# A chain of attention blocks on 8 cores: the first self-attention's projections taken before the normalisation's root is known

## The chip, the cores and the metric

The kernel runs on all 8 cores of one Trainium2 chip, each with 2 of the 16 sequences. The metric is device microseconds of the slowest core. Each core has five engines that run their own lists of instructions and meet at semaphores: TensorE (PE, its weight loads PEld), VectorE (DVE), ScalarE (ACT), GpSimd (POOL) and SyncE (SP), which only issues transfers.

## The reference

Four layers follow each other on x (16 sequences of 64 tokens, 128 features) with a context of the same shape, everything in float32. What matters here is the first self-attention, with 16 heads of 8 features:

```python
h = (x - mean) / sqrt(var + 1e-5) * ln1_g + ln1_b
q = (h @ sa_wq + sa_bq) * 8 ** -0.5
k = h @ sa_wk + sa_bk
v = h @ sa_wv + sa_bv
q, k = apply_rope(q), apply_rope(k)   # x1*cos - x2*sin, x2*cos + x1*sin on halves of a head
a = softmax(causal(q k^T)) v
x = x + a @ sa_wo + sa_bo
```

A cross-attention with rotary angles, a GELU block, a second layer (cross-attention, SiLU block), a third (cross-attention of the ten best tokens) and a fourth (self-attention, cross-attention, a mixture of 8 experts with two chosen per token) come after it. They are untouched by the change except for the places of their bias columns in a table.

## The kernel before, in words

One core holds its 128 tokens in one 128x128 tile with features on partitions, so that every stage is a handful of instructions on 128x128 tiles and the whole program is one straight list per engine, written out by hand (the blocks from line 280 on). There is no loop over tiles and no planner: an instruction runs when its engine reaches it and its semaphores are there. Weights come in through two queues, SP's (lines 281 to 298) and ScalarE's (400 to 402), in the order of first use.

The head of the program, up to the first scores, goes as follows. TensorE runs filler matmuls (`keep_warm`, line 803) until x has landed, centres x by a product with a matrix (997), and sums the squares that ScalarE takes (418) by a product with 1/128 (`variance`, 834 for the epsilon and 839 for the squares). ScalarE takes the logarithm (412) and the exponential with -0.5 (414): this is the root, one per token. VectorE multiplies centred x by gain and root (599) and adds the bias (601): the features. TensorE projects keys and queries from them, each once with the plain and once with the turned weight (halves of a head swapped; 1003 to 1007, `project_queries`), folds an output weight (883, 892), centres the context (1012), projects values (851) and puts the causal mask into the four score banks by a product of the identity with the mask (1017). VectorE casts identity and mask to bfloat16 (681, 682) once the table late_sb is there, and then rotates keys and queries in six instructions (`rope_biased`, 604 to 606): (plain + bias) x cosine, (turned + turned bias) x sine, and their sum. ScalarE (475) and GpSimd (348) spread the keys over four slots. Then the scores start (873).

Before that GpSimd builds centring matrix and identity (317), turns the query weight (320) and fills the value tiles with zeros (321). After the key spread it prepares the next attention: gain (326), two turned weights (352, 353), bias on the stream (335), and later the rotated bias of that attention (360 to 362). Each of these waits in GpSimd's list behind the ones above it.

Behind the scores an attention takes maxima (615) and shifts (621, 443), transposes (961), exponentials (451), denominators and value products (970, where the ones come from late_sb), reciprocals (645) and joins the heads. Small bias products fill gaps of TensorE's list there (892).

## Time and profile before

| | us |
|---|---|
| median of 3 runs (lowest, highest) | 91.27 (91.23, 94.04) |
| the profiled execution | 90.39 |
| its span, slowest core | 88.2 |
| spans of the 8 cores | 87.5 to 88.2 |

| engine | busy us | share of the span | instructions |
|---|---|---|---|
| PE | 78.4 | 89% | 1006 |
| DVE | 43.2 | 49% | 148 |
| ACT | 47.7 | 54% | 145 |
| POOL | 19.9 | 23% | 39 |

The span runs from a core's first to its last instruction, the profiled execution's time from the launch to the end. TensorE's 89% holds filler matmuls and overlapping ends and does not say that it bounds. A chain of waits is followed back from the last instruction; a view of it over a window follows the last instruction of that window. In a timeline neighbouring instructions of one line are merged (x8), and the time beside the start is that of the merged piece.

### The profile page before, as it was taken

What the parts mean: (1) busy time and instruction counts of PE and PEld (TensorE: products, weight loads), DVE (VectorE), ACT (ScalarE), POOL (GpSimd) and SP (SyncE); (2) the same over time, 40 slices, a digit from 0 to 9 for tenths busy, and PEclk for the clock granted to TensorE, in tenths of its full rate; (3) what the DMA queues carried; (4) which work ended last, traced back from release to release, by engine and by line L of the source; (5) the groups of instructions that cost most, each with busy time, mean ns of one, the idle gap of its engine ahead of it and who ended that gap; (6) DMA issues with size and microseconds to landing.
All of it is one profiled execution on the core that took longest, in us unless ns stands there. A gap on an engine that the chain in (4) does not pass through costs nothing.

```text
span 88.2 us, 2485 instructions; the slowest of 8 cores (87.5 to 88.2 us)
## 1 busy us (share of the span) xinstructions
PE 78.4 (89%) x1006; PEld 62.0 (70%) x1006; DVE 43.2 (49%) x148; ACT 47.7 (54%) x145; POOL 19.9 (23%) x39
## 2 busy tenths in 40 slices
PE   6997799788999998989879797999899899999980
PEld 4557568565789983758648573777467699998980
DVE  2014697646673336561397549863765255211220
ACT  0540656431736961796757232913361888885750
POOL 3270635870007037007003920002000000000000
PEclk9999999999999999999999999999999999999999
DMA  0889999999997100000000000000000000000001
GB/s 21 142 237 306 310 261 296 286 313 364 312 357 305 59 7 0 0 7 0 0 0 0 7 0 0 0 7 0 0 0 7 0 0 0 0 0 7 0 0 33
DMA packets 2907, 8.04 MB, mean 91 GB/s; under 512 B 712, under 2 KB 1616, under 8 KB 2640
## 3 DMA queue, kind: packets, MB, share of 16 engines
q1 hardware_dynamic: 2464, 7.66, 28.2%
q10 hardware_dynamic: 432, 0.23, 0.9%
q8 instruction: 8, 0.13, 0.6%
q14 instruction: 3, 0.02, 0.1%
HBM read 7.82 MB, written 0.07 MB: 89 GB/s over the span
## 4 chain that ended last, share of the span: by engine, by line
PE 63%; DVE 17%; DMA 7%; ACT 3%; issue 3%; POOL 2%; SPq 1%; DVEq 0%
PE ps_s L1119 8%; PE ps_s L961 8%; DMA late_sb<-in_late 7%; PE ps_s L970 6%; DVE row_max L615 5%; PE ps_k L1129 4%; PE ps_q L1129 4%; PE ps_s L873 3%; PE ps_k L839 2%; PE ps_s L861 2%; PE ps_x L817 2%; PE ps_x L826 2%; DVE shifted L621 2%; DVE rden L645 2%; PE ps_q L842 2%
## 5 line engine op out<-in xcount | busy, mean ns | idle before, releaser
L552 ACT ACTIVATE hid_e<-ps_s,moe_cols_sb 128x128 f32<-128x128 f32 x32 | 11.4, 367 | 3.0 <-PE ps_s L1119 1.0
L1119 PE MATMUL ps_s<-feat,moe_sb 128*128 128x128 f32 x64 | 12.0, 277 | 0.3 <-DVE feat L601 0.3
L961 PE MATMUL ps_s<-ident,shifted 128*128 128x128 f32 x48 | 9.3, 292 | 2.3 <-DVE shifted L621 2.1
L443 ACT ACTIVATE shifted<-ps_s,row_max 128x64 f32<-128x64 f32 x24 | 5.6, 315 | 9.8 <-DVE row_max L615 9.8
L615 DVE TENSOR_REDUCE row_max<-ps_s 128x4 f32<-128x256 f32 x24 | 9.0, 416 | 3.2 <-PE ps_s L873 3.2
L451 ACT ACTIVATE probs_t<-ps_s 128x256 f32<-128x256 f32 x24 | 8.7, 386 | 3.0 <-PE ps_s L961 3.0
L1119 PEld LDWEIGHTS ps_s<-feat,moe_sb 128*128 128x128 f32 x64 | 9.5, 192 | 0.6 <-DVE feat L601 0.6
L405 ACT ACT_TABLE_LOAD x6 | 7.7, 1283 | 2.2 <-issue 2.1
L645 DVE RECIPROCAL rden<-ps_s 128x64 f32<-128x64 f32 x11 | 6.1, 558 | 4.5 <-PE ps_s L970 4.4
L961 PEld LDWEIGHTS ps_s<-ident,shifted 128*128 128x128 f32 x48 | 5.2, 144 | 4.3 <-DVE shifted L621 3.1
L873 PE MATMUL ps_s<-keys,queries 32*64 32x256 f32 x96 | 6.5, 384 | 1.3 <-DVE queries L606 0.5
L803 PE MATMUL ps_s<-zeros 128*32 128x256 bf16 x37 | 6.4, 328 | 0.9 <-POOL zeros L314 0.9
L621 DVE TENSOR_TENSOR shifted<-ps_s,row_max 128x256 f32<-128x256 f32 x18 | 6.9, 413 | 0.0
L418 ACT ACTIVATE squares<-ps_x 128x128 f32<-128x128 f32 x6 | 1.7, 278 | 9.1 <-PE ps_x L826 8.0
L1129 PE MATMUL ps_q<-moe_sb,hid_e 128*128 128x128 f32 x32 | 6.3, 278 | 0.0
L1129 PE MATMUL ps_k<-moe_sb,hid_e 128*128 128x128 f32 x32 | 5.9, 280 | 0.0
L873 PEld LDWEIGHTS ps_s<-keys,queries 32*64 32x64 f32 x96 | 3.4, 131 | 3.4 <-ACT keys L475 0.8
L335 POOL TENSOR_SCALAR stream_next<-stream,cols_sb 128x128 f32<-128x128 f32 x3 | 1.8, 606 | 16.7 <-DVE stream L577 16.7
L803 PEld LDWEIGHTS ps_s<-zeros 128*32 128x32 bf16 x37 | 3.7, 112 | 2.3 <-POOL zeros L314 0.9
L970 PE MATMUL ps_s<-probs_t,late_sb 128*32 128x64 f32 x192 | 5.2, 225 | 0.0
L970 PE MATMUL ps_s<-probs_t,values 128*32 128x64 f32 x192 | 4.9, 219 | 0.0
L1129 PEld LDWEIGHTS ps_q<-moe_sb,hid_e 128*128 128x128 f32 x32 | 4.9, 192 | 0.0
(214 smaller groups left out, 149.9 us busy)
## 6 DMA issues: line engine op xcount, KB each, us to landing
moe_sb<-in_moe_w SPq DMA_DIRECT2D x2, 2048.0 KB
w_sb<-in_weights SPq DMA_DIRECT2D x4, 320.0 KB, 10.0
mlp_sb<-in_mlp_w SPq DMA_DIRECT2D x2, 512.0 KB, 9.1
w2t_sb<-in_w2t SPq DMA_DIRECT2D x1, 256.0 KB, 6.2
w_sb<-in_weights SPq DMA_DIRECT2D x1, 256.0 KB, 8.6
w_sb<-in_weights SPq DMA_DIRECT2D x1, 192.0 KB, 5.1
late_sb<-in_late SPq DMA_DIRECT2D x1, 152.0 KB, 6.0
w_sb<-in_weights ACTq DMA_DIRECT2D x1, 128.0 KB, 3.0
```

Source lines behind the costliest of these rows:

```text
L405: nc.scalar.preload_act_table_set(name)
L451: nc.scalar.activation(probs_t[:, b], both, ACT.Exp, scale=SCALE).then_inc(probs_ready, 1)
L552: nc.scalar.activation(hid_e[:, e % 2, c, :], ps_s[:, c, 0:P], ACT.Gelu, bias=moe_cols_sb[:, i:i + 1]).then_inc(expert_active, 1)
L615: v.tensor_reduce(row_max[:, b], scores[b % STRIPS], AX_X, ALU.max, negate=(b == ACT_BANK)).then_inc(row_max_ready, 1)
L621: v.tensor_tensor(shifted[:, b].rearrange("p (t k) -> p t k", t=SLOTS), scores[b % STRIPS], most, ALU.subtract).then_inc(shift_done, 1)
L645: v.reciprocal(rden[:, s], ps_s[:, s * STRIPS, 0:SEQ]).then_inc(den_inverted, 1)
L803: mm(bank[0:BLOCK_F, WARM_N:2 * WARM_N], zeros16[:, :].broadcast_to([P, BLOCK_F]), zeros16[:, :].broadcast_to([P, WARM_N]), start=True, st ...
L873: ins = mm(ps_s[h * SEQ:(h + 1) * SEQ, s * STRIPS + g, 0:SLOTS * SEQ], queries[r, s], keys[r, a, s].rearrange("p t k -> p (t k)"), start=n ...
L961: ins = nc.tensor.transpose(ps_s[:, b, at:at + HALVES * SEQ], shifted[:, b, j * BLOCK:(j + 1) * BLOCK], ident[:, :])
L970: ins = mm(ps_s[k * BLOCK_F:(k + 1) * BLOCK_F, s * STRIPS + (what is not None), 0:SEQ], cells[:, h * HALF_F:h * HALF_F + BLOCK_F], probs_t ...
L1119: mm(ps_s[:, c, 0:P], moe1_sb[:, e, c * P:(c + 1) * P], feat[:, :], start=True, stop=True).then_inc(expert_hidden, 1)
L1129: ins = mm(ps_e[e % 2][:, 0:D], hid_e[:, e % 2, c, :], moe2_sb[:, e, c, :], start=(c == 0), stop=(c == CH - 1))
```

## The change: what it does

Keys and queries are projected from x that is centred and multiplied by the gain but not yet by the root, so the four products stand before the root in TensorE's list instead of after it. The root, which is one number per token, is multiplied into the tables of cosine and sine (`rooted_angles`), and each rotation becomes one product over both halves (plain and turned, 256 wide) and one sum over three terms (`rope_first`), the third being the rotated bias. That bias now contains the normalisation's bias through the weight: four products with one column (`first_smalls`), one small add on VectorE (`first_biases`), and then a rotation, that of the keys on VectorE, that of the queries on GpSimd. GpSimd also makes the features, which only the values still need, between the query bias and the key spread, and turns the key weight, which ScalarE did. ScalarE casts identity and mask in VectorE's place, and spreads the keys before it copies the fold. The fill of zeros is cut in two. On the queues the columns table goes to SP's second place and early_sb, which now holds the mask too, to ScalarE's second. The wait for late_sb goes from VectorE's casts to TensorE's denominators. Of the fillers 8 and 6 remain of 12, 2 and 8, and the opening variance product stands before the centring. The kernel's later functions get other numbers for the same columns and semaphores; those lines are left out.

```diff
-SMALL = [("sa0", "bo"), ...
+SMALL = [("sa0", "bk"), ("sa0", "bkr"), ("sa0", "bq"), ("sa0", "bqr"), ("sa0", "bo"), ...
-for _n, _w in (("slot", SLOTS), ("cos", SEQ), ("sin", SEQ)):
+for _n, _w in (("slot", SLOTS), ("cos", SEQ), ("sin", SEQ), ("causal", SEQ)):
...
-WARM = {"start": 12, "first square": 2, "first root": 8}
+WARM = {"start": 8, "first root": 6}
...
@@ SP and ScalarE's DMA queues
             sp.dma_start(x_first[:, :], x_in).then_inc(x_loaded, 16)
-            sp.dma_start(early_sb[:, :], early).then_inc(early_loaded, 16)
+            sp.dma_start(cols_sb[:, :], cols).then_inc(cols_loaded, 16)
...
             act.dma_start(w_sb[:, 0:2, :], weights[:, 0:2, :]).then_inc(qk_loaded, 16)
-            act.dma_start(cols_sb[:, :], cols).then_inc(cols_loaded, 16)
+            act.dma_start(early_sb[:, :], early).then_inc(early_loaded, 16)
@@ GpSimd
+            zeros_first = values[:, 0:3].rearrange("p a b t f -> p (a b t f)")
+            zeros_last = values[:, 3:].rearrange("p a b t f -> p (a b t f)")
+            pool.memset(zeros_first, 0.0).then_inc(zeros_made, 1)
             pool.wait_ge(qk_loaded, 16)
-            pool.tensor_copy(as_halves(turned_weight("sa0", "q")), turned(weight("sa0", "q"))).then_inc(q_turned, 1)
-            pool.memset(values[:, :, :, :, :].rearrange("p a b t f -> p (a b t f)"), 0.0).then_inc(zeros_made, 1)
+            for which in "kq":
+                pool.tensor_copy(as_halves(turned_weight("sa0", which)), turned(weight("sa0", which))).then_inc(sa0_turned, 1)
+            pool.memset(zeros_last, 0.0).then_inc(zeros_made, 1)
+
+            pool.wait_ge(early_loaded, 16)
+            pool.wait_ge(first_biases, 1)
+            pool.wait_ge(cols_loaded, 16)
+            pool.tensor_scalar(roped_bias[:, 0], table("cos"), small("sa0", "bq"), None, ALU.mult)
+            link(pool.tensor_scalar(roped_bias[:, 1], table("sin"), small("sa0", "bqr"), None, ALU.mult))
+            pool.tensor_tensor(rope_q[:, 2], both(roped_bias[:, 0]), both(roped_bias[:, 1]), ALU.add).then_inc(query_bias_roped, 1)
...
+            pool.wait_ge(first_copied, 1)
+            pool.wait_ge(root_ready, 1)
+            pool.tensor_tensor(feat_a[:, :], centred_sb[:, :], root[:, :], ALU.mult).then_inc(pool_feat_a, 1)
+            pool.wait_ge(pool_feat_a, 1)
+            pool.tensor_scalar(feat[:, :], feat_a[:, :], col("sa0", "b"), None, ALU.add).then_inc(feat_ready, 1)
+
             pool.wait_ge(keys_roped, 1)
-            pool.tensor_tensor(keys[:, 0, :, ACT_SLOTS:SLOTS, :], spread(rope_k[:, 2] ...
+            pool.tensor_tensor(keys[:, 0, :, ACT_SLOTS:SLOTS, :], spread(rope_k[:, 3] ...
@@ ScalarE
             take_root("sa0")
-            act.wait_ge(qk_loaded, 16)
-            nc.scalar.copy(as_halves(turned_weight("sa0", "k")), turned(weight("sa0", "k"))).then_inc(k_turned, 1)
             act.wait_ge(cols_loaded, 16)
             act.wait_ge(early_loaded, 16)
-
+            act.wait_ge(ident_made, 1)
+            nc.scalar.copy(ident16[:, :], ident[:, :])
+            nc.scalar.copy(causal16[:, :], table("causal")).then_inc(mask_made, 1)
+
+            act.wait_ge(keys_roped, 1)
+            for t in range(ACT_SLOTS):
+                ins = nc.scalar.activation(keys[:, 0, :, t, :], rope_k[:, 3], ACT.Copy, scale=table("slot")[:, t:t + 1])
+            ins.then_inc(keys_act_spread, 1)
...
@@ VectorE
+            def rope_first(n, ps, parts, dst):
+
+                v.tensor_tensor(parts[:, 0:2], ps.rearrange("p (t s q) -> p t s q", t=2, s=SEQS_CORE), rooted_angles[:, :, :, :], ALU.mult).then_inc(first_products, 1)
+                dve.wait_ge(first_products, n + 1)
+                return v.tensor_reduce(dst, parts[:, 0:3].rearrange("p t s q -> p (s q) t"), AX_X, ALU.add)
...
             dve.wait_ge(cols_loaded, 16)
-            features("sa0", 1)
-            dve.wait_ge(ident_made, 1)
-            dve.wait_ge(late_loaded, 16)
-            v.tensor_copy(ident16[:, :], ident[:, :])
-            v.tensor_copy(causal16[:, :], table("causal")).then_inc(mask_made, 1)
+            dve.wait_ge(squared, 1)
+            v.tensor_scalar(centred_sb[:, :], ps_centred, col("sa0", "g"), None, ALU.mult).then_inc(first_copied, 1)
+            dve.wait_ge(first_smalls, 2)
+            first = COLS.index(("sa0", "sbk"))
+            v.tensor_tensor(small_sb[:, 0:4], ps_u[:, 0:4], cols_sb[:, first:first + 4], ALU.add).then_inc(first_biases, 1)
             dve.wait_ge(early_loaded, 16)
+            dve.wait_ge(first_biases, 1)
+            link(v.tensor_scalar(rope_k[:, 0], angles("cos"), small("sa0", "bk"), None, ALU.mult))
+            v.scalar_tensor_tensor(rope_k[:, 2], angles("sin"), small("sa0", "bkr"), rope_k[:, 0], ALU.mult, ALU.add)
+            wait_root("sa0")
+            at, width = EARLY["cos"][0], 2 * SEQ
+            v.tensor_tensor(rooted_angles[:, :, :, :], early_sb[:, at:at + width] ..., root[:, :] ..., ALU.mult).then_inc(angles_rooted, 1)
+            dve.wait_ge(angles_rooted, 1)
             dve.wait_ge(k_projected, 1)
-            rope_biased("sa0", "k", ps_k[:, P:3 * P], rope_k, rope_k[:, 2]).then_inc(keys_roped, 1)
+            rope_first(0, ps_s[:, 0, 0:2 * P], rope_k, rope_k[:, 3].rearrange("p s q -> p (s q)")).then_inc(keys_roped, 1)
             dve.wait_ge(q_projected, 1)
-            rope_biased("sa0", "q", ps_q, rope_q, queries[:, :, :]).then_inc(queries_ready, 1)
+            dve.wait_ge(query_bias_roped, 1)
+            rope_first(1, ps_q[:, 0:2 * P], rope_q, queries[:, :, :].rearrange("p s q -> p (s q)")).then_inc(queries_ready, 1)
             shift("sa0")
@@ TensorE
                 pe.wait_ge(values_ready, VALUED.index(name) + 1)
+                if name == "sa0":
+                    pe.wait_ge(late_loaded, 16)
...
             pe.wait_ge(sums_made, 1)
+            open_variance()
             pe.wait_ge(centre_made, 1)
             pe.wait_ge(x_loaded, 16)
             mm(ps_centred, centre[:, :], x_first[:, :], start=True, stop=True).then_inc(centred_ready, 1)
-            keep_warm(WARM["first square"], ps_s[:, 3])
-            variance("sa0")
+            pe.wait_ge(cols_loaded, 16)
+            pe.wait_ge(qk_loaded, 16)
+            mm(ps_u[:, 0:1], weight("sa0", "k"), col("sa0", "b"), start=True, stop=True)
+            mm(ps_u[:, 2:3], weight("sa0", "q"), col("sa0", "b"), start=True, stop=True).then_inc(first_smalls, 1)
+            close_variance("sa0")
+            pe.wait_ge(sa0_turned, 2)
+            mm(ps_u[:, 1:2], turned_weight("sa0", "k"), col("sa0", "b"), start=True, stop=True)
+            mm(ps_u[:, 3:4], turned_weight("sa0", "q"), col("sa0", "b"), start=True, stop=True).then_inc(first_smalls, 1)
+            pe.wait_ge(first_copied, 1)
+            mm(ps_s[:, 0, 0:P], weight("sa0", "k"), centred_sb[:, :], start=True, stop=True)
+            mm(ps_s[:, 0, P:2 * P], turned_weight("sa0", "k"), centred_sb[:, :], start=True, stop=True).then_inc(k_projected, 1)
+            project_queries(weight("sa0", "q"), centred_sb[:, :], turned_weight("sa0", "q"))
             keep_warm(WARM["first root"], ps_s[:, 3])
-            pe.wait_ge(qk_loaded, 16)
-            pe.wait_ge(feat_ready, 1)
-            mm(ps_k[:, P:2 * P], weight("sa0", "k"), feat[:, :], start=True, stop=True)
-            pe.wait_ge(k_turned, 1)
-            mm(ps_k[:, 2 * P:3 * P], turned_weight("sa0", "k"), feat[:, :], start=True, stop=True).then_inc(k_projected, 1)
-            pe.wait_ge(q_turned, 1)
-            project_queries(weight("sa0", "q"), feat[:, :], turned_weight("sa0", "q"))
             pe.wait_ge(w_loaded["sa0"], 16)
             fold_output("sa0", fold_b)
             fold_bias("sa0", "bo", 0).then_inc(small0_made, 1)
             pe.wait_ge(ctx_loaded, 16)
+            pe.wait_ge(first_biases, 1)
             mm(ps_u[:, 0:P], centre[:, :], ctx_sb[:, :], start=True, stop=True)
+            pe.wait_ge(feat_ready, 1)
             project_values("sa0", feat, ps_u[:, P:2 * P])
             pe.wait_ge(mask_made, 1)
+            pe.wait_ge(first_products, 1)
```

## Rows read from the trace of the kernel before

**Rows 1.** View of all cores: span, mean granted TensorE clock.

```profile
core 1: 88.2 us, clock 1.000
...
core 3: 87.5 us, clock 1.000
```

**Rows 2.** Chain of waits, core 1: start us, us, what.

```profile
1.16 0.42 SPq L282
...
2.09 6.02 DMA late_sb<-in_late
...
10.43 0.66 PE ps_s L873 x8
...
12.70 0.34 PE ps_x L892 x4
```

**Rows 3.** Chain of waits, core 3.

```profile
9.74 0.66 PE ps_s L873 x8
```

**Rows 4.** Chain of waits, core 7.

```profile
6.38 0.32 ACT root L414
...
9.42 0.38 PE ps_u L851 x8
9.80 0.54 PE ps_s L1017 x4
...
10.41 0.61 PE ps_s L873 x5
```

**Rows 5.** Timeline, TensorE of core 1: start us, busy us, engine, line, op, tiles.

```profile
0.88 2.74 PE L803 MATMUL ps_s<-zeros 128*32 128x256 bf16 x12 [0.88 <-POOL zeros L314]
...
5.54 1.06 PE L803 MATMUL ps_s<-zeros 128*32 128x256 bf16 x8
```

**Rows 6.** Timeline, TensorE of core 7.

```profile
3.55 0.80 PE L997 MATMUL ps_x<-x_first,centre 128*128 128x128 f32 x2
...
4.82 0.80 PE L834 MATMUL ps_k<-eps_col,mean_of 128*128 128x128 f32 x2
5.41 0.63 PE L839 MATMUL ps_k<-squares,mean_of 128*128 128x128 f32 x2
```

**Rows 7.** Timeline, ScalarE of core 7.

```profile
4.45 0.28 ACT L418 ACTIVATE squares<-ps_x 128x128 f32<-128x128 f32 x1 [1.05 <-PE ps_x L997]
```

**Rows 8.** DMA issues of core 7: KB, us from issue to landing.

```profile
early_sb<-in_early SPq DMA_DIRECT2D x1, 66.0 KB, 2.2
```

**Rows 9.** DMA issues of core 6.

```profile
early_sb<-in_early SPq DMA_DIRECT2D x1, 66.0 KB, 3.8
```

**Rows 10.** Timeline, VectorE of core 1.

```profile
8.70 0.34 DVE L605 SCALAR_TENSOR_TENSOR rope_k<-ps_k,cols_sb,early_sb 128x128 f32<-128x128 f32 x1
9.08 0.29 DVE L606 TENSOR_TENSOR rope_k<-rope_k 128x128 f32<-128x128 f32 x1
...
9.93 0.36 DVE L606 TENSOR_TENSOR queries<-rope_q 128x128 f32<-128x128 f32 x1
...
11.79 0.41 DVE L621 TENSOR_TENSOR shifted<-ps_s,row_max 128x256 f32<-128x256 f32 x1
...
13.84 0.15 DVE L632 TENSOR_TENSOR small_sb<-ps_x,cols_sb 128x3 f32<-128x3 f32 x1
```

**Rows 11.** Timeline, GpSimd of core 1.

```profile
9.53 0.61 POOL L348 TENSOR_TENSOR keys<-rope_k,early_sb 128x256 f32<-128x256 f32 x1 [3.51 <-DVE rope_k L606]
...
11.22 0.61 POOL L335 TENSOR_SCALAR stream_next<-x_first,small_sb 128x128 f32<-128x128 f32 x1
14.09 0.45 POOL L360 TENSOR_SCALAR roped_bias<-early_sb,small_sb 128x64 f32<-128x64 f32 x1 [2.25 <-DVE small_sb L632]
14.51 0.56 POOL L361 TENSOR_SCALAR roped_bias<-early_sb,small_sb 128x64 f32<-128x64 f32 x1
...
16.43 0.45 POOL L367 TENSOR_TENSOR ctx_hat<-ctx_centred,ctx_root 128x128 f32<-128x128 f32 x1
16.99 0.44 POOL L369 TENSOR_SCALAR ctx_feat<-ctx_hat,cols_sb 128x128 f32<-128x128 f32 x1
```

More of the change, by code:

```diff
@@ L94 @@
 _at = 0
-for _n, _w in (("causal", SEQ), ("ones", 3 * HALF_F), ("fold", SEQ), ("before", SEQ), ("before8", EXPERTS * EXPERTS)):
+for _n, _w in (("ones", 3 * HALF_F), ("fold", SEQ), ("before", SEQ), ("before8", EXPERTS * EXPERTS)):
     LATE[_n] = (_at, _w)
@@ L149, in build @@
         feat_a, feat = sb("feat_a", [P, P]), sb("feat", [P, P])
-        rope_q, rope_k = (sb(f"rope_{k}", [P, 3, SEQS_CORE, SEQ]) for k in "qk")
+        rope_q, rope_k = (sb(f"rope_{k}", [P, 4, SEQS_CORE, SEQ]) for k in "qk")
+        rooted_angles = sb("rooted_angles", [P, 2, SEQS_CORE, SEQ])
         queries_a = sb("queries_a", [P, SEQS_CORE, SEQ])
@@ L269, in slots, with both @@
             return table("slot")[:, first:SLOTS].rearrange("p (o b q) -> p o b q", o=1, q=1).broadcast_to([P, SEQS_CORE, SLOTS - first, SEQ])
+        def both(ap):
+            return ap.rearrange("p (o q) -> p o q", o=1).broadcast_to([P, SEQS_CORE, SEQ])
         def angles(name):
@@ L471, in _ @@
             nc.scalar.copy(woc_sb[:, 0, :], fold_b).then_inc(woc_act_copied, 1)
-            act.wait_ge(keys_roped, 1)
-            for t in range(ACT_SLOTS):
-                ins = nc.scalar.activation(keys[:, 0, :, t, :], rope_k[:, 2], ACT.Copy, scale=table("slot")[:, t:t + 1])
-            ins.then_inc(keys_act_spread, 1)
             place_values("sa0", ps_u[:, P:2 * P])
@@ L721, in _ @@
             shift("ca1")
-            copy_folds(3, (), (5, 1))
+            copy_folds(3, (), (9, 1))
             normalize("ca1")
@@ L744, in _ @@
                                        table("slot").rearrange("p (t k) -> p t k", k=1).broadcast_to([P, SLOTS, SEQ]), ALU.add, ALU.mult).then_inc(keys_placed, 1)
-            features("sa3", 2)
+            features("sa3", 1)
             shift("sa3")
-            copy_folds(5, ((woc_sb[:, 3, :], fold_b),), (13, 2))
+            copy_folds(5, ((woc_sb[:, 3, :], fold_b),), (17, 2))
             normalize("sa3")
@@ L760, in _ @@
             add_stream("ca3")
-            features("moe", 3)
+            features("moe", 2)
             router_b = moe_cols_sb[:, len(MOE_COLS):MOE_N]
@@ L828, in join_heads, with open_variance, close_variance @@
                     mm(ps_stream, weight(name, "o"), heads, start=True, stop=True).then_inc(stream_ready, 1)
-            def variance(name):
-                if name == "ff0":
-                    pe.wait_ge(biases_ready, 1)
+            def open_variance():
                 mm(ps_variance, mean_of[:, :], eps_col[:, :].broadcast_to([P, P]), start=True, stop=False)
+            def close_variance(name):
                 if name == "ca1":
@@ L839, in variance @@
                 mm(ps_variance, mean_of[:, :], squares[:, :], start=False, stop=True).then_inc(variance_ready, 1)
+            def variance(name):
+                if name == "ff0":
+                    pe.wait_ge(biases_ready, 1)
+                open_variance()
+                close_variance(name)
             def project_queries(w, src, w_turned=None):
@@ L994, in _ @@
             pe.wait_ge(sums_made, 1)
+            open_variance()
             pe.wait_ge(centre_made, 1)
```

23 lines of the change are left out of this document (13 added, 10 removed).

## The prediction, on record before the change was run

> **What bounds the kernel now.** I read the view of all cores first: core 1 ends last at 88.2 us, core 3 first at 87.5 [rows 1]. Then the chain of waits, core by core, up to the first score product (L873). On core 1 it hangs on one transfer: late_sb, issued at 2.09, takes 6.02 us, and the two casts of identity and mask on VectorE, and behind them all of the rotary arithmetic, queue behind it; the scores start at 10.43 [rows 2]. On core 3 they start at 9.74 [rows 3]. On core 7, where the table came in time, they start at 10.41: the chain runs from the root of the variance (6.38) through features, projections, values and mask [rows 4]. From the first score to the end it is 88.2 - 10.43 = 77.8 us on core 1 and 87.5 - 9.74 = 77.8 on core 3 [rows 1 to 3]. So the rest of the kernel moves as one block, and the change is worth what it does to the start of the scores on the slowest core. The profiled execution took 90.39 us, 2.2 more than its span; the median of the runs shown is 91.27, 0.88 above it. The sum is made against the profiled execution, and its difference is added to the median. 2% is 1.8 us, about what a measurement of this kernel tells from no change.
>
> One thing differs between the cores. The granted clock reads 1.000 [rows 1], but on core 1 the twelve filler matmuls at the start take 2.74 us (0.23 each: 256 columns near the 1.2 GHz level), eight of the same at 5.54 take 1.06 (0.13 each, near 2.4 GHz) [rows 5]. Core 1 has changed levels by 5.5; core 7 has not: there two passes of a 128-wide product still take 5.41 - 4.82 = 0.59 us [rows 6].
>
> **The change part by part, on a core like 7.**
> *Ahead of the variance.* Four start fillers fewer: a third of the 2.74, 0.91, earlier, so the opening variance product starts at 2.64 instead of standing behind the centring; with 0.59 for it, the centring product can start at 3.23 rather than 3.55 [rows 5, 6], or as before if x is not there. New between the centring and the closing variance product are two one-column products of the bias, and with them waits for the columns and the weights. Two such products take 0.34 at the full level [rows 2], so about 0.68 at half of it. 3.23 + 0.59 + 0.68 = 4.50; the squares, 4.45 + 0.28 - 3.55 = 1.18 after the centring's start [rows 6, 7], are ready at 4.41. The closing product so starts at 4.5 rather than 5.41 [rows 6], and the root comes 0.9 earlier.
>
> *The columns' landing.* The columns table now stands second on SP's queue, where early_sb stood: issued at 1.16 [rows 2], that landed 2.2 us later on core 7 and 3.8 later on core 6 [rows 8, 9] (the quickest and the slowest of eight; five took over 3.2). 28 KB instead of 66 speak for the quick end, the same place in the queue for the slow one; both ends stay in the range, 3.4 to 5.0. I take 4.3 for the worst core: from there 0.68 of small products puts the closing product at 5.0.
>
> *From there to the new biases.* Closing product 0.59, two more small products on turned weights 0.68, VectorE's add 0.15 [rows 2, 6, 10], and a hand-over of 0.04 on either side of it: the biases stand 1.5 us after the closing product starts, at 6.0 with early columns and 6.5 with mine.
>
> *VectorE's list after the biases*: cosine product 0.29, sine product and sum 0.34, angles times root 0.41, key product 0.41, key sum, query product 0.41, query sum [rows 10]. A sum of three over 384 elements is not in the trace: by the step from 0.29 at 128 to 0.41 at 256 it is 0.54, the nearest row; 0.41 if the third term is free, 0.82 if the stride doubles it. With 0.04 between dependent ones (9.04 to 9.08) that is 3.1 us, and 0.14 to TensorE (10.29 to 10.43 [rows 2, 10]): scores 3.3 after the biases.
>
> *GpSimd's list after the biases* is the one I find longer. It wakes 0.10 after VectorE's add (13.99 to 14.09), then cosine and sine of the query bias (14.09 to 15.07, 0.98), 0.11, their sum at 128 wide 0.45, and only then the features it took over from VectorE: product 0.45, 0.11, and the one-operation bias add, 0.61 [rows 10, 11]. Features stand 2.8 after the biases. Value products wait for them, the mask products stand behind those in TensorE's order: 0.14 + 0.38 + 0.54 [rows 4], so the scores start 3.9 us after the biases. The key spread, 0.61 [rows 11], follows the features and is ready 3.4 after; the keys' own sum (2.1 after) hides there. The root is not waited for: it is there before the biases' rotation is done.
>
> *Edits costed at nothing.* The projections run while VectorE rotates the biases. The mask's casts move to ScalarE, which is idle after Exp. The wait for the late table moves to the denominators, which come after 12.70, 4.6 us past its landing at 8.11 [rows 2]. Two shorter fills instead of one lie in GpSimd's idle time before the biases. The six later fillers stand ahead of a wait for weights. If these covers go, each costs its duration, under 0.6 us.
>
> *GpSimd beside VectorE.* On core 1 the query sum, both of whose inputs are in SBUF, took 0.36 instead of 0.29 beside a GpSimd product, and GpSimd's sine product 0.56 against 0.45 [rows 10, 11]; that 0.11 is in the sum already. The Trainium skill (SBUF — State Buffer, "Who interferes with whom") says that a VectorE instruction with two SBUF inputs and a GpSimd one that reads SBUF exclude each other for the whole instruction. The trace does not show that: the sum started at 9.93, inside the product of 9.53 to 10.14, and ended at 10.29. By it the sum above would be 0.7 longer, by the rows it stands.
>
> **Sum.** Early columns: 6.0 + 3.9 = 9.9, a gain of 0.5 on core 7. My columns: 6.5 + 3.9 = 10.4, against 10.43 now for the slowest. The wait for the late table goes (on core 1), and GpSimd's list is late in its place: about 91.3 us, no change.
>
> **Rivals.**
> 1. *VectorE's list sets the start*, because GpSimd's short operations cost less than rows from a later, busier stretch say, and the columns land early everywhere. For: 28 KB only, and a two-operand add of the same size takes 0.44 (16.99), not 0.61 [rows 11]. Against: every price of that list is a measured one. Scores at 6.0 + 3.3 = 9.3, 1.1 earlier: 90.2.
> 2. *The columns' landing decides, on a core still at the lower level* (the other side). The closing product stands behind two products that wait for the columns; before, nothing ahead of the root did. With 3.8 us, landing at 4.96, the closing product starts at 5.65, scores at 7.15 + 3.9 = 11.05: 0.6 later, 91.9. It decides from a landing of about 4.3 on. For: five of eight landings of that slot were past 3.2, and the slowest core counts. Against: smaller transfer; a core at the full level regains 0.7.
> 3. *The lower clock level lasts longer on some core.* Eight fillers stand before the first projection where there were 22, and one-column products with waits stand in their place. A core that is still low at the first scores pays 0.92 once more for values and mask [rows 4], and double for the 0.66 of scores [rows 2] and the products after: 1.6 to 2.2 above the forecast, 93.1. The Trainium skill (TensorE: Matmul & The Clock Gate, "What's actually happening") has the throttled state as the default that activity releases, which is the same mechanism; the trace agrees in that core 1 rose while fillers kept TensorE at work, and no run here shows it with gaps.
> 4. *VectorE and GpSimd hold each other up.* The sine sum and the angle product, both with two SBUF inputs, fall on GpSimd's cosine and sine. If each stops GpSimd for its whole length, its list grows by 0.34 + 0.41 [rows 10] less the 0.11 already in it: 91.9. Against it stands the query sum above.
> 5. *No list takes the old wait's place*: root to scores in VectorE's part alone, scores at 8.6: 89.4. Everything above speaks against it.
>
> **Chances.** Forecast (90.8 to 91.7) 0.40, rival 1 0.20, rival 2 0.24, rival 3 0.07, rival 4 0.05, rival 5 0.04. The range 90.1 to 92.4 takes in the forecast, rival 4, most of rivals 1 and 2 and both ends of the landing; rivals 3 and 5 stay out. Faster by over 2%: rival 5 and the edge of rival 1, 0.06. Slower by over 2%: rival 3 and the worst of rival 2, 0.09. Within 2%: 0.85.
>
> **What would show it.** In the chain of waits the late table is gone. GpSimd's feature add ends some 2.8 us after VectorE's small add, and the value products start on it; if the query sum is the last before the scores, rival 1 holds. The first small product starts right after the columns' landing on the slowest core (rival 2) or after the centring. Mask products of 0.9 instead of 0.54, or fillers of 0.23 after 7 us, mean rival 3. The stretch from first score to end stays 77.8; if it doesn't, the block argument is wrong, and with it all of the above.

## The result, and the profile after

The changed kernel takes 94.54 us (median of 4 runs, 94.30 to 94.92) against 91.38 for the kernel before beside it: a ratio of 1.036, 95% interval 1.031 to 1.040. It is slower by 3.2 us, and the prediction of 91.3 us (90.1 to 92.4) is wrong. Medians are of all executions; ratios and intervals leave out those in a slower state of the chip, in which some cores show a lower granted clock, so the two need not agree to the last tenth. The profiled execution took 94.49 us, 2.3 more than its span. View of all cores, the kernel after (span, mean granted TensorE clock):

```profile
core 0: 91.8 us, clock 1.000
...
core 4: 88.1 us, clock 1.000
...
core 6: 92.2 us, clock 1.000
```

The reader is to see how far the cores now differ: 4.1 us between cores 4 and 6, where it was 0.7 between cores 1 and 3 [rows 1]. Core 4 ends where the cores of before ended. The granted clock reads 1.000 on both and explains nothing. The chain of waits of core 6, the slowest (start us, us, what):

```profile
1.15 3.13 DMA cols_sb<-in_cols
4.28 0.04 issue
4.33 0.59 PE ps_u L1048 x2
4.91 0.43 PE ps_u L1049 x2
...
7.25 0.43 PE ps_s L1056 x2
...
8.54 1.39 PE ps_s L841 x6
9.93 0.73 PE ps_x L928 x2
...
11.51 0.63 PE ps_u L896 x8
12.13 0.97 PE ps_s L1071 x4
13.10 1.91 PE ps_s L918 x16
```

From the columns' landing at 4.28 to the first score at 13.10 the chain never leaves TensorE. The late table is gone from it, as forecast, and no list of VectorE or GpSimd has come in its place. A two-pass product takes 0.43 us here, and a one-column one (L1049) no less than one of 128 columns (L1056). The six fillers take 1.39, and the four mask products 0.97, where they took 0.54 before [rows 4]. These are the durations of the 1.2 GHz level. The chain of core 4:

```profile
1.62 5.93 DMA w_sb<-in_weights
...
7.69 0.46 PE ps_x L928 x2
...
8.59 0.38 PE ps_u L896 x8
8.97 0.54 PE ps_s L1071 x4
9.52 0.60 PE ps_s L918 x8
```

The same instructions at the 2.4 GHz level: value products 0.38 instead of 0.63, mask 0.54 instead of 0.97, and first scores 0.2 to 0.9 us earlier than on the three cores of before [rows 2 to 4]. On this core the chain starts with a transfer of weights that lands at 7.55; GpSimd's features, the bound of the forecast, are ready at 8.41, just ahead of the value products. TensorE's timeline of the two cores shows where they part. Core 6, then core 4 (start us, busy us, engine, line, op, tiles, count; spans of overlapping products):

```profile
4.33 0.59 PE L1048 MATMUL ps_u<-cols_sb,w_sb 128*128 128x1 f32 x2 [0.40 <-DMA cols_sb<-in_cols]
4.77 0.57 PE L1049 MATMUL ps_u<-cols_sb,w_sb 128*128 128x1 f32 x2
...
7.05 0.63 PE L1056 MATMUL ps_s<-centred_sb,turned_sb 128*128 128x128 f32 x2
```

```profile
3.71 0.42 PE L1048 MATMUL ps_u<-cols_sb,w_sb 128*128 128x1 f32 x2
4.00 0.42 PE L1049 MATMUL ps_u<-cols_sb,w_sb 128*128 128x1 f32 x2
...
5.28 0.39 PE L1056 MATMUL ps_s<-centred_sb,turned_sb 128*128 128x128 f32 x2
```

Core 4 rose to the full level at 4.2, inside the first of its two pairs of one-column products (L1048 and L1049; the second is L1052 and L1053): L1049 took 0.42 there and 0.57 on core 6. Core 6 rose at 15.3, in the first product behind the scores (L924). From 4.33 up to there its TensorE was busy almost throughout. Read in this way off the timeline of each core (the first product or filler of a shorter duration, to within some 0.3 us), the rise came at 4.3 to 6.8 us on the eight cores of before, and at 15.2, 8.5, 10.2, 10.1, 4.2, 9.9, 15.3 and 8.7 after (cores 0 to 7). The two latest are the two slowest cores, 0 and 6.

The rest of the loss lies behind the scores. From first score to end it is 92.2 - 13.10 = 79.1 us on core 6, against 77.8 before. The sixteen score products and the list after them, still at the low level, make some 0.7 of the 1.3. The other 0.6 is the output transfer (DMA issues, KB and us from issue to landing; before on core 1, then after on core 6):

```profile
out<-mix SPq DMA_DIRECT2D x1, 64.0 KB, 1.6
```

```profile
out<-mix SPq DMA_DIRECT2D x1, 64.0 KB, 2.2
```

It took 1.5 to 1.6 on every core of before and 2.0 to 2.4 on every core after.

### The profile page after: what moved, and what is told of

Its sections match the earlier page's. It is cut to its first block, busy times and chain, and to the rows that moved or that the text cites. A ratio compares the mean times of both kernels' runs of the same rounds, so it can differ in the third digit from the quotient of the medians.

```text
span 92.2 us, 2496 instructions; the slowest of 8 cores (88.1 to 92.2 us)
## 1 busy us (share of the span) xinstructions
PE 82.7 (90%) x1006; PEld 65.5 (71%) x1006; DVE 44.2 (48%) x147; ACT 48.1 (52%) x146; POOL 22.6 (25%) x46
## 4 chain that ended last, share of the span: by engine, by line
PE 72%; DVE 13%; DMA 3%; ACT 3%; issue 3%; POOL 2%; SPq 0%; DVEq 0%
PE ps_s L1173 8%; PE ps_s L1006 8%; PE ps_s L1017 5%; PE ps_k L1183 4%; DVE row_max L637 4%; PE ps_q L1183 4%; PE ps_s L918 4%; DMA cols_sb<-in_cols 3%; PE ps_k L878 3%; PE ps_s L906 2%; PE ps_x L855 2%; PE ps_q L887 2%; PE ps_x L864 2%; DVE rden L667 2%; PE ps_x L937 2%
## 5 line engine op out<-in xcount | busy, mean ns | idle before, releaser
L574 ACT ACTIVATE hid_e<-ps_s,moe_cols_sb 128x128 f32<-128x128 f32 x32 | 11.4, 367 | 3.0 <-PE ps_s L1173 1.0
L466 ACT ACTIVATE shifted<-ps_s,row_max 128x64 f32<-128x64 f32 x24 | 5.6, 314 | 10.8 <-DVE row_max L637 10.8
L918 PE MATMUL ps_s<-keys,queries 32*64 32x256 f32 x96 | 7.4, 427 | 0.8 <-ACT queries L552 0.4
L841 PE MATMUL ps_s<-zeros 128*32 128x256 bf16 x29 | 5.4, 343 | 0.9 <-POOL zeros L320 0.9
L352 POOL TENSOR_SCALAR stream_next<-stream,cols_sb 128x128 f32<-128x128 f32 x3 | 1.8, 605 | 16.7 <-DVE stream L599 16.7
L435 ACT ACTIVATE logs<-ps_k 128x128 f32<-128x128 f32 x7 | 1.9, 277 | 5.8 <-PE ps_k L878 5.8
## 6 DMA issues: line engine op xcount, KB each, us to landing
mlp_sb<-in_mlp_w SPq DMA_DIRECT2D x2, 512.0 KB, 10.2
```

Of the source, the lines that this page charges most:

```text
L466: ins = nc.scalar.activation(shifted[:, ACT_BANK, keys_t], ps_s[:, ACT_BANK, keys_t], ACT.Identity, bias=row_max[:, ACT_BANK, t:t + 1])
L574: nc.scalar.activation(hid_e[:, e % 2, c, :], ps_s[:, c, 0:P], ACT.Gelu, bias=moe_cols_sb[:, i:i + 1]).then_inc(expert_active, 1)
L918: ins = mm(ps_s[h * SEQ:(h + 1) * SEQ, s * STRIPS + g, 0:SLOTS * SEQ], queries[r, s], keys[r, a, s].rearrange("p t k -> p (t k)"), start=n ...
```

## The experiments

All ratios are to the kernel before, run beside them (median 90.60 to 90.77; beside the change it was 91.38, so the 3.6% is too little rather than too much). "Rise" is the time at which TensorE reaches the full level, over the eight cores. "Thin" stands for a product of 128x128 float32 weights with one column.

**Fewer fillers alone**, on the kernel before.

```
-WARM = {"start": 12, "first square": 2, "first root": 8}
+WARM = {"start": 8, "first square": 0, "first root": 6}
```

> The kernel before with the changed kernel's numbers of fillers (8 at the start, none after the centring, 6 after the variance; 14 instead of 22) and nothing else of the change. Theory A, the clock: thinner work on TensorE in the head lets the lower level last to 8 us and more on some cores, and TensorE's list of the head then runs at half speed; this kernel then loses as well, 92.5 to 95 us, with the level rising after 8 us on its slowest core. Theory B, the columns' landing and the two one-column products ahead of the closing variance product: neither is in this kernel, so 91.0 to 91.6. Theory C, GpSimd's longer list: not in this kernel, 91.0 to 91.6.

Measured: 91.91 us, ratio 1.011 (1.006 to 1.015). Rise at 4.5 on one core and at 8.75 to 10.8 on the others, first scores at 10.1 to 11.3. The fillers that the change leaves out do count, but they cost 1.1% here, against 3.6% for the whole change, and no core came near 15 us.

**The changed kernel with the old fillers.**

```
-WARM = {"start": 8, "first root": 6}
+WARM = {"start": 12, "first square": 2, "first root": 8}
...
+            keep_warm(WARM["first square"], ps_s[:, 3])
```

> The changed kernel with the fillers of the kernel before at their places (12 at the start, 2 after the centring, 8 after the projections). Theory A, the clock: the level rises by about 7 us on all cores, first scores by 10.5, 91.0 to 92.5 us. Theory B, the columns: the fillers at the start put the centring 0.9 later, the rest as in the changed kernel, 94.5 to 95.4. Theory C, GpSimd's list: it starts 0.9 later too, 94.5 to 95.4.

Measured: 95.62 us, ratio 1.052 (1.046 to 1.058). Rise at 3.9 to 6.0 on four cores, 13.2 to 16.7 on the other four, first scores up to 14.4. With every filler back the kernel is slower still, so fewer fillers are not what the change loses by. That the cores fall into two kinds, with nothing between 6.0 and 13.2, was new.

**The four thin products widened**, everything else as in the change.

```
-            mm(ps_u[:, 0:1], weight("sa0", "k"), col("sa0", "b"), start=True, stop=True)
+            mm(ps_u[:, 0*P:1*P], weight("sa0", "k"), col("sa0", "b").broadcast_to([P, P]), start=True, stop=True)
```

(the same for the other three; VectorE's add reads the first column of each)

> The changed kernel with the four one-column bias products widened to 128 equal columns: the same weights loaded, the same waits, four times 127 columns more through TensorE. Theory A, the clock, where it is the thinness of these products that keeps the level low: the level rises earlier than in the changed kernel on most cores, 91.5 to 93.5 us; if the missing fillers alone do it, 94 to 94.8. Theories B and C: 94.4 to 94.9, as the list of each is the same or a little longer.

Measured: 91.95 us, ratio 1.010 (1.002 to 1.018). Rise at 4.4 to 9.0, first scores at 9.8 to 11.4. Same weights, waits, order and fillers, and each product does 128 times the columns; the loss falls from 3.6% to 1.0%. What is left is about what the fewer fillers cost alone, but the longer output transfer (2.0 to 2.3 us here) is in it too.

**The first pair of thin products behind the closing variance product.**

```
-            pe.wait_ge(cols_loaded, 16)
-            pe.wait_ge(qk_loaded, 16)
-            mm(ps_u[:, 0:1], ...); mm(ps_u[:, 2:3], ...)
             close_variance("sa0")
+            (the same four lines here)
```

> The changed kernel with the first pair of one-column products, and the waits for columns and weights, behind the closing variance product instead of ahead of it. Theory B, the columns' landing ahead of the root: the root comes up to 0.9 us earlier, but the new biases stand where they stood, so 0 to 0.9 less, 93.6 to 94.5 us. Theory A, the clock: no filler comes back, the level rises as late as in the changed kernel, 94 to 95. Theory C: GpSimd starts on the biases, which come no earlier, 94.5.

Measured: 94.89 us, ratio 1.044 (1.036 to 1.051), rise at 4.6 to 15.3, first scores up to 13.0. The wait for the columns ahead of the root is not the cause.

**Four thin products alone, in the kernel before**: on operands that are there already, results unused, with no wait.

```
             keep_warm(WARM["first square"], ps_s[:, 3])
+            mm(ps_u[:, 0:1], centre[:, :], eps_col[:, :], start=True, stop=True)
+            mm(ps_u[:, 1:2], centre[:, :], eps_col[:, :], start=True, stop=True)
             variance("sa0")
+            (two more, into columns 2 and 3)
             keep_warm(WARM["first root"], ps_s[:, 3])
```

> The kernel before, with four float32 products of one column added (128x128 weights, two ahead of the variance and two behind it, from operands that are there already, results unused); no wait, queue, table or filler is changed. Theory A (the one-column products are what keeps TensorE at 1.2 GHz): with the 22 fillers kept, the rise to the full level moves from 4.3 to 6.8 us in the kernel before to 8.5 us or later on several cores, the first scores of the slowest core from 10.4 to 12 us or later, the median to 92.5 to 95, ratio 1.02 or more. Rival B (it takes the waits between the products, or the fewer fillers, as well): four products cost their own time, at most 4 x 0.4 us at the low level and behind the biases' wait, rise within 1 us of before, ratio within 1.01. The issue time of the output transfer stays 1.6 us under both.

Measured: 93.88 us, ratio 1.035 (1.030 to 1.039). That is as much as the whole change loses, from four products that take 1.6 us on a core at the low level. The chain of waits of this kernel, core 3 and then core 0:

```profile
3.62 0.73 PE ps_x L997 x2
4.35 0.54 PE ps_s L803 x2
4.89 0.52 PE ps_u L999 x2
...
7.54 1.82 PE ps_s L803 x8
9.36 0.73 PE ps_k L1007 x2
...
13.57 0.60 PE ps_s L873 x8
```

```profile
3.62 0.44 PE ps_x L997 x2
4.06 0.32 PE ps_s L803 x2
4.38 0.31 PE ps_u L999 x2
...
9.85 0.66 PE ps_s L873 x8
```

On core 0 two fillers took 0.32 just ahead of the first thin product (L999): the level had risen, and it stayed up. On core 3 they took 0.54, and even the eight fillers behind the thin products still took 0.23 each. Cores 0, 4, 6 and 7 rose at 3.8 to 4.2 and end at 87.6 to 88.0; cores 1, 2, 3 and 5 rose at 12.9 to 13.7 and end at 91.2 to 91.8.

**Wide products, later tiles moved by 32 bytes more** (against the longer output transfer: the change's four more columns of biases had moved every later tile).

```
-        small_sb = sb("small_sb", [P, len(SMALL)])
+        small_sb = sb("small_sb", [P, len(SMALL) + 13])
```

> The changed kernel with the four bias products widened to 128 equal columns, as in the run above of that kind (91.95 us, output transfer 2.0 us from issue to landing), and one thing more: the tile of the summed biases is made 13 columns longer, so that the tiles behind it lie 64 bytes on from where the kernel before has them instead of 32. Theory C (the output transfer grew from 1.6 to 2.0 us because the change's four more columns moved the last tile off its old alignment): 1.6 us from issue to landing on all cores, and 0.4 us less in all, 91.5 us. Rival D (the swapped queues, the resized tables or the order of the transfers): 2.0 us again, 91.95 us.

Measured: 92.37 us, ratio 1.017 (1.012 to 1.022), output transfer 2.0 to 2.3. Theory C is refuted.

**Wide products with the old fillers**: the edits of the second and third experiment together, on the kernel of the run just above.

> The kernel just named with the kernel before's numbers of fillers (12, 2 behind the centring product, 8 behind the first projections). Theory A (level): with nothing thin left, the fillers matter as they do in the kernel before (8 fewer there cost 1.1 per cent): rise at 4.3 to 7 us on every core, first scores of the slowest core at 9.5 to 10.2, median 90.3 to 91.0, ratio 0.99 to 1.00. Rival B (the waits for columns and weights between the products hold the level down as well): rise at 8 us or later on some cores, first scores past 11, ratio 1.01 or more.

Measured: 92.38 us, ratio 1.018 (1.012 to 1.024). Rise at 3.8 to 6.3, as expected, and no gain from it: a miss for the price, not for the level. First scores at 10.2 to 11.3. Twelve fillers and the opening variance product now stand ahead of the centring, and the wide products ahead of the biases. Chain of waits, core 4:

```profile
4.34 0.34 PE ps_x L1045 x2
4.68 2.77 issue
7.45 0.54 POOL roped_bias L336
7.99 0.71 POOL roped_bias L337
...
10.42 0.45 PE ps_u L896 x8
```

Here at last is the bound that the prediction had put first: GpSimd's list from the biases to the features (7.45 to 10.37, 2.9 us), and then the value products.

**GpSimd relieved**, on the kernel just above: ScalarE makes the rotated query bias, VectorE sums four terms instead of three, and the mask stands ahead of the wait for the value weights.

```
+            nc.scalar.activation(rope_q[:, 2], angles("cos"), ACT.Copy, scale=small("sa0", "bq")).then_inc(query_bias_roped, 1)
+            nc.scalar.activation(rope_q[:, 3], angles("sin"), ACT.Copy, scale=small("sa0", "bqr")).then_inc(query_bias_roped, 1)
```

> The same with GpSimd relieved: cos x bq and sin x bqr are made by ScalarE behind its two casts (two activations of 0.28 us) and summed by VectorE in one sum of four terms instead of three, so GpSimd makes the features right behind the root; the mask products stand ahead of the wait for the value weights on TensorE. If the first scores hang on GpSimd's list and then TensorE's, as in the changed kernel's core 4 (features 8.40, keys 8.98, scores 9.45): features at about 6.7, keys at 8.2, queries at 8.6, scores at 8.7 to 9.2 on most cores and 9.5 on the slowest, median 89.6 to 90.3, ratio 0.985 to 0.995. If the level rises late there, no gain over the kernel above.

Measured: 91.86 us, ratio 1.012 (1.008 to 1.017), first scores at 10.2 to 11.3. The features came at 8.35 instead of the 6.7 that was expected, and the gain was given back on VectorE (timeline, core 1):

```profile
8.37 0.59 DVE L684 TENSOR_REDUCE rope_k<-rope_k 128x128 f32<-128x384 f32 x1
8.88 0.41 DVE L682 TENSOR_TENSOR rope_q<-ps_q,rooted_angles 128x256 f32<-128x256 f32 x1
9.32 1.04 DVE L684 TENSOR_REDUCE queries<-rope_q 128x128 f32<-128x512 f32 x1
```

A third more elements took 1.04 instead of 0.59, and the scores start right behind it.

**The thin products behind the projections**, with the old fillers. The whole variance and the four projections come first; the rest of the list is ordered to suit (angles ahead of the biases, ScalarE and GpSimd share the query bias).

```
             project_queries(weight("sa0", "q"), centred_sb[:, :], turned_weight("sa0", "q"))
+            pe.wait_ge(cols_loaded, 16)
+            (the four one-column products here, unchanged)
             keep_warm(WARM["first root"], ps_s[:, 3])
```

> The changed kernel with its list ordered anew: 12 fillers, the centring, 2 fillers, the whole variance and the four projections come first, and the four one-column products only behind them (8 fillers after), VectorE makes the rooted angles ahead of the biases, ScalarE makes cos x bq and sin x bqr and GpSimd adds them behind the features, and the mask stands ahead of the wait for the value weights. Theory A (one-column products hold TensorE at 1.2 GHz only where it has not risen yet, as the cores show that had risen at 3.8 us ahead of four such products in the kernel before and stayed): rise at 4 to 7 us on most cores, first scores about 3.7 us behind the root (angles 0.42, sums of biases 0.16, key bias 0.64, two products 0.84, two sums 1.2, gaps 0.4), so 9.2 to 9.9 there; a core that has not risen at 5.5 us stays low to 12 us and starts past 11.5, median 90.3 to 91 with none such, 92.5 to 94 with one. Rival B (the place does not matter): rises past 10 us on half of the cores, as in the change, 93.5 or more.

Measured: 91.60 us, ratio 1.010 (1.006 to 1.015). Rise at 4.2 to 6.9 on all eight cores, so the same four products, put where the level has risen, do not keep it down. The latest core, 3 (timeline of TensorE):

```profile
6.26 0.63 PE L1054 MATMUL ps_s<-centred_sb,turned_sb 128*128 128x128 f32 x2
6.69 0.44 PE L889 MATMUL ps_q<-centred_sb,w_sb 128*128 128x128 f32 x2
6.97 0.39 PE L891 MATMUL ps_q<-centred_sb,turned_sb 128*128 128x128 f32 x2
7.19 0.28 PE L1057 MATMUL ps_u<-cols_sb,w_sb 128*128 128x1 f32 x2
```

It rose during the third projection and was at the full level when the thin ones came. The size was missed: first scores at 10.0 to 11.1, not 9.2 to 9.9, because VectorE waited from 7.23 to 8.18 on this core for the biases that now come last.

**The same with wide products.** The edit is the widening shown above.

> The same with the four products widened to 128 equal columns, four times 0.22 us at the full level instead of 0.11. Theory A: rise at 4 to 7 us on all cores, first scores of the slowest core at 9.5 to 10.2, and with the output transfer at 2.0 us a median of 90.3 to 91.0, ratio 0.995 to 1.005. Rival (the list of VectorE, 3.7 us behind the root, is longer than in the kernel before, so that the new way is no shorter at the full level either): first scores at 10.3 or later, ratio 1.01.

Measured: 91.67 us, ratio 1.011 (1.007 to 1.015), rise at 3.8 to 6.2, first scores at 10.0 to 11.0. Behind the rise, thin and wide are the same. The rival holds: at the full level the new way is no shorter than the old one.

**The swap of the two first tables alone**, on the kernel before.

```
-            sp.dma_start(early_sb[:, :], early).then_inc(early_loaded, 16)
+            sp.dma_start(cols_sb[:, :], cols).then_inc(cols_loaded, 16)
```

(and the reverse on ScalarE's queue)

> The kernel before with the two first tables swapped on their queues alone (columns second on SyncE's, early table second on ScalarE's). Theory D1 (the swap is what made the output transfer longer): 2.0 us from issue to landing instead of 1.6 on all cores, 91.1 us, ratio 1.004. Rival D2 (the resized tables or something else of the change): 1.6 us. The first scores still wait for the late table, 9.7 to 10.5 us, and stay put under both.

Measured: 90.84 us, ratio 1.002 (0.998 to 1.005), output transfer 1.5 to 1.7. The swap is not what made that longer. The scores did not stay put: six cores started at 9.5 to 10.4 and two at 11.4 and 11.6, those that rose at 9.7 and 10.2. The kernel before has its own spread in the rise.

**The mask in the early table alone**, on the kernel before.

```
-for _n, _w in (("slot", SLOTS), ("cos", SEQ), ("sin", SEQ)):
+for _n, _w in (("slot", SLOTS), ("cos", SEQ), ("sin", SEQ), ("causal", SEQ)):
...
-            dve.wait_ge(late_loaded, 16)
+            dve.wait_ge(early_loaded, 16)
             v.tensor_copy(ident16[:, :], ident[:, :])
```

> The kernel before with one part of the change alone: the causal mask moves from the late table into the early one (66 to 98 KB, 152 to 120 KB), so the casts and the rope no longer wait for the late table; queues, fillers, features and projections as before. Expected by the change's own list with the level untouched: VectorE's rope of the keys starts behind the first two projections (7.95 on the slowest core of before) instead of behind the late table (8.44), first scores 0.3 to 0.5 us earlier, 9.6 to 10.0, median 0.3 to 0.5 us below before, ratio 0.994 to 0.997. Rival: the larger early table lands later and the variance's chain, not the late table, sets the start: no difference. If the resized tables are what made the output transfer longer, it takes 2.0 us here, and the gain is gone.

Measured: 91.37 us, ratio 1.004 (0.999 to 1.008), output transfer 1.5 to 1.6. On core 1 the casts now stand at 7.39, 0.7 ahead of the late table's landing before [rows 2], and the first scores at 9.6 to 10.3. Core 1, chain of waits:

```profile
6.38 0.32 ACT root L414
...
7.62 0.46 PE ps_k L1005 x2
...
9.42 0.38 PE ps_u L851 x8
9.80 0.54 PE ps_s L1019 x4
10.35 0.66 PE ps_s L873 x8
```

These are the times of core 7 before [rows 4]. The rival holds: behind the late table stood TensorE's own list from the root. But 10.35 against 10.43 [rows 2] is not the price of the wait, as core 1 rose at 6.5 in this run and at 5.1 before. That price can be read off the kernel before: cores 0, 2 and 5, which rose at 5.2 to 5.4 there, had their chain on TensorE's list and started at 10.05 to 10.13, so the late table cost core 1 some 0.3 to 0.4 us. Cores 6 and 7, the last to rise, started at 10.41 by the same list, so for the slowest core its going is worth 0.02.

**The output's tile where the change has it**, on the kernel before (an unused tile of 2080 bytes a partition ahead of it).

```
+        unused = sb("unused", [P, 520])
         mix = sb("mix", [P, EXPERTS + 1, D])
```

> The kernel before with an unused tile of 2080 bytes per partition put ahead of the tile that the output is read from, which then lies where the changed kernel has it; nothing else is touched. Theory E (the place of that tile makes the output transfer longer): 2.0 us or more from issue to landing on all cores and a median 0.4 us above before, ratio 1.004. Rival F (something in what the changed kernel runs or waits for): 1.6 us and no difference.

Measured: 90.63 us, ratio 1.000 (0.996 to 1.004), output transfer 1.5 to 1.8.

**The same tile moved on in the kernel with wide products behind the projections** (an unused tile of 504 columns).

> The kernel with the wide products behind the projections (91.67 us, output transfer 2.0 to 2.3 us) and an unused tile of 2016 bytes per partition ahead of the output's tile, so that this lies 4096 bytes on from its place in the kernel before. Theory E with a place that matters by its remainder: 1.6 us and a median of 91.2 to 91.3. Rival F, or a place that matters in another way: 2.0 us and 91.7.

Measured: 91.57 us, ratio 1.008 (1.004 to 1.013), output transfer 2.0 to 2.3. Theory E is refuted by both.

**The parts of the change that bring no thin product**, on the kernel before: the mask in the early table, and the variance opened ahead of the centring in place of two fillers.

```
-WARM = {"start": 12, "first square": 2, "first root": 8}
+WARM = {"start": 10, "first square": 2, "first root": 8}
...
+            mm(ps_variance, mean_of[:, :], eps_col[:, :].broadcast_to([P, P]), start=True, stop=False)
             pe.wait_ge(centre_made, 1)
```

> The kernel before with two parts of the change that bring no thin product: the mask in the early table, and the variance opened with its epsilon product ahead of the centring, in place of 2 of the 12 fillers. The list from the centring to the closing variance is shorter by one two-pass product, 0.22 us at the full level and 0.43 at the low one, and nothing waits for the late table. Expected if the level rises as in the kernel before: first scores at 9.4 to 10.1, median 90.0 to 90.5, ratio 0.993 to 0.999, output transfer 1.6 us. Rival: with two fillers fewer ahead of the centring the level rises later on some cores, as with 8 fillers fewer (9 to 11 us), and the median stands at 91 to 92, ratio 1.005 to 1.015.

Measured: median 90.14 us, ratio 0.999 (0.994 to 1.003), rise at 3.9 to 7.0, first scores at 9.4 to 10.0 on all cores. The start of the scores moved as expected, but a gain of a few tenths cannot be told from the spread of the runs: seven of the twelve executions (89.97 to 90.14) lie below the lowest of before beside them (90.28), and the other five at 90.9 to 91.3. No kernel here beats the one before measurably.

## Why the prediction was wrong, point by point

**The step that failed** is the term for the one-column products. The prediction put them into the sum by their time alone, 0.34 a pair at the full level and 0.68 at half of it, and let the products behind them run at the full level. The time was sized about right: on core 6 the pairs took 0.87 (4.33 to 5.20) and 0.71 (5.77 to 6.48). What they cost is the level, and that stood only in rival 3, with a chance of 0.07. The mechanism of rival 3 is what happened, and its signs are in the trace: mask products at 0.97, and fillers of 0.23 after 7 us. But the prediction rested it on the fillers that go, and named the one-column products only as what stands in their place "with waits". The fewer fillers alone cost 1.1%. Four thin products cost 3.5% without any wait, in a kernel that was otherwise untouched, and widening them brought the loss of the change from 3.6% to 1.0%. In its profile the kernel before had risen by 6.8 us on all cores; on cores that had not risen when the thin products stood there, the rise came at 12.9 to 13.7 in the kernel before with them and at 8.5 to 15.3 in the change. Three cores rose inside their first pair, core 4 of the change and cores 0 and 7 with the old fillers; what decides between the two kinds of core was not found.

**Its price** was short as well. 93.1 counted values, mask, scores and the products after at double time. On core 6 everything from the columns on was at double time, and all of it in the chain: of the "edits costed at nothing" four projections, 1.9 us, and the fillers, 1.39; and from the list that was there before, fold 0.73 and 0.22 and context 0.64, which the sum did not have. The prediction said of an edit that it costs its duration if the cover goes, "under 0.6 us" each; together these are 4.9.

**What held.** The opening product came at 2.70 (forecast 2.64), the worst columns at 4.36 (4.3, where the pick between 3.4 and 5.0 was luck in part), the closing product on core 6 at 5.20 (5.0). VectorE's small add ended at 6.82 (6.5). GpSimd's list took 3.0 us from there (2.8) and VectorE's 3.2 (3.1), its sum of three 0.59 (0.54). Features and queries were ready at 9.85 and 10.0 on core 6. By the prediction's own 0.14 + 0.38 + 0.54 behind the features the scores would have started at 10.9, 0.5 past its 10.4, with TensorE free and at the full level. TensorE's list put them at 13.1.

**The forecast's other premise**, that the late table sets the scores on the slowest core and its removal is worth what stands behind it, was too kind: it held core 1 alone, and two other cores started 0.02 us ahead of that one without it. With the rise restored the change's way still costs 1.0% (behind the projections), not nothing: first scores at 11.1 on the slowest core instead of 10.4, and 0.4 us of output transfer.

**Rival 1** did not come about, and **rival 5** neither. **Rival 2** has its sign in the trace, as the chain of core 6 starts with the columns and the first small product waits 0.40 us for them; but with the pair and its waits behind the closing product the kernel takes 94.89, so this is not what it loses by. **Rival 4** is not what the rows show: beside VectorE's two-input operations GpSimd's cosine and sine took 0.55 and 0.68 on core 6, 0.22 together more than in [rows 11], where whole exclusion asked for 0.64. The sentence of the Trainium skill that was weighed there (SBUF — State Buffer, "Who interferes with whom") would have made that list longer by three times what was measured, so the measurement decides.

**The block of 77.8 us** did not stay: 78.6 on core 4 (88.1 - 9.52), where the output transfer took 2.4 instead of 1.6, and 79.1 on core 6. By the prediction's own words that made the argument wrong; the block moves as one only if the clock level at its start and its last transfer do not change.

**What stays open** is the output transfer. It took 2.0 us or more in every kernel made from the changed one and mostly 1.6 in every one made from the kernel before. The swap of the queues, the sizes of the tables, 32 bytes of alignment and the place of the tile have each been tried and do not do it. The traces do show what goes with it: one 8 KB packet on a queue that the profile names "instruction". DMA queues over the first 1.1 us from the issue of the output (packets, MB, share of the engines), the kernel after on core 6, then before on core 1:

```profile
q1 hardware_dynamic: 111, 0.05, 16.6%
q14 instruction: 1, 0.01, 2.3%
```

```profile
q1 hardware_dynamic: 125, 0.06, 18.2%
```

In all 80 profiled transfers of the changed kernel and the nine made from it this packet starts 0.65 to 1.05 us after the issue, and the output takes 1.96 to 2.40 us. In all 56 of the kernel before and the six made from it the packet starts past 1.1 us, and the output takes 1.54 to 1.78. No run moves this packet alone, so it is not shown that it causes the delay.

## What to carry to other kernels

Price a new TensorE instruction near the start of a kernel twice: by its time, and by what the clock level does if it stands ahead of the rise; read that level from the durations of products that recur, core by core, because the granted clock reads 1.000 at either level. Where small products must be early, put them behind work that has been seen to raise the level, as here behind the projections, or make them as wide as the others. Before a wait is removed, write down the list that stands beside it, core by core: here the wait held one core of eight, and the list beside it put two others 0.02 us ahead of that one.

## What the runs showed of the hardware that was not expected

- Four one-column float32 products, 1.6 us of work, parted the cores of one execution. Four cores had risen ahead of them, at 3.8 to 4.2 us, stayed up, and ended at 87.6 to 88.0, where the kernel before ends. Four had not, and rose at 12.9 to 13.7, with TensorE busy all the time between; in the kernel before the last core rose at 6.8. The Trainium skill (TensorE: Matmul & The Clock Gate, "What's actually happening") has two levels with the lower one as the default. The traces agree: a two-pass product comes in steps of 0.43 or of 0.22 us.
- VectorE's sum over four terms (128x512) took 1.04 us and over three (128x384) 0.59, where a third more elements would make 0.79. Why is not known.
- The 64 KB output transfer takes 1.5 to 1.8 us or 2.0 to 2.4, and which of the two goes with when one 8 KB packet of the instruction queue starts (past 1.1 us, or 0.65 to 1.05 us, after the output's issue; 136 transfers). That it is the cause is not shown.
